# Placing the edge scatters, the zeroing and the group additions of a graph layer differently

**Profiler page.** The page is one execution under the profiler, slowest core; times in us unless marked ns, Lnnn a source line. Parts: engine busy times, 40 slices in busy tenths (PEclk is TensorE's granted clock), DMA queues, the critical chain, the costliest instruction groups (busy, mean ns, idle before and its releaser), DMA issues. The chain is left out here.

```text
span 1918.1 us, 29575 instructions
## 1 busy us (share of the span) xinstructions
PE 1734.7 (90%) x10116; PEld 957.1 (50%) x10116; DVE 1096.9 (57%) x2063; ACT 595.2 (31%) x816; POOL 500.0 (26%) x512
## 2 busy tenths in 40 slices
PE   7999999999999999999989999999939999999800
PEld 3454444444455544555545544444437766667500
DVE  6767868654576335676653312344447667776365
ACT  4432323222265301333221111001025556555311
POOL 2221121278645572000000000222221111111066
PEclk9999999999999999999999999999959999999955
DMA  5210101201110144111221111133168888888554
GB/s 226 81 55 23 45 23 45 78 23 44 45 44 22 36 147 131 44 44 63 85 76 54 60 44 44 66 125 105 55 263 286 302 307 310 300 302 304 213 180 146
DMA packets 68619, 232.38 MB, mean 121 GB/s; under 512 B 12352, under 2 KB 12608, under 8 KB 68544
## 3 DMA queue, kind: packets, MB, share of 16 engines
q1 hardware_dynamic: 39600, 141.80, 20.9%
q0 software_dynamic: 28944, 89.59, 13.4%
HBM read 187.02 MB, written 44.34 MB: 121 GB/s over the span
## 5 line engine op out<-in xcount | busy, mean ns | idle before, releaser
L755 PE MATMUL ps<-wslot,act_hi 128*128 128x512 f16 x1280 | 487.4, 381 | 4.3 <-DVE wslot L1442 1.8
L756 PE MATMUL ps<-wslot,act_hi 128*128 128x512 f16 x1280 | 487.2, 381 | 0.0
L757 PE MATMUL ps<-wslot,act_lo 128*128 128x512 f16 x1280 | 487.1, 381 | 0.0
L757 PEld LDWEIGHTS ps<-wslot,act_lo 128*128 128x128 f16 (+1 forms) x1280 | 125.7, 98 | 152.4 <-issue 2.5
L755 PEld LDWEIGHTS ps<-wslot,act_hi 128*128 128x128 f16 (+1 forms) x1280 | 125.7, 98 | 143.8 <-issue 5.1
L756 PEld LDWEIGHTS ps<-wslot,act_hi 128*128 128x128 f16 (+1 forms) x1280 | 125.7, 98 | 138.6 <-issue 1.9
L2022 DVE SCALAR_TENSOR_TENSOR wslot<-stage,wslot 128x1024 f16<-128x1024 f32 x128 | 152.9, 1223 | 52.9 <-ACT wslot L1398 52.4
L524 POOL DMA_INDIRECT bucket_rows<-pay,idx x157 | 166.6, 1061 | 49.6 <-issue 45.0
L1146 PE MATMUL ps<-xT_hi,wslot 128*128 128x256 f16 x544 | 149.0, 274 | 0.0
L1147 PE MATMUL ps<-xT_lo,wslot 128*128 128x256 f16 x544 | 149.0, 274 | 0.0
L1148 PE MATMUL ps<-xT_hi,wslot 128*128 128x256 f16 x544 | 148.9, 274 | 0.0
(11 more groups left out here) (299 smaller groups left out, 2915.8 us busy)
## 6 DMA issues: line engine op xcount, KB each, us to landing
stage<-in_weights SPq DMA_DIRECT2D x208, 512.0 KB, 4.9
moe_rows<-yo POOLq DMA_DIRECT2D x34, 512.0 KB
b_bc<-in_b SPq DMA_DIRECT2D x17, 512.0 KB, 6.3
xin<-in_x SPq DMA_DIRECT2D x10, 512.0 KB, 5.9
xin<-in_x POOLq DMA_DIRECT2D x10, 512.0 KB, 4.8
mixed<-mo POOLq DMA_DIRECT2D x10, 512.0 KB, 5.1
xm<-mixed POOLq DMA_DIRECT2D x10, 512.0 KB, 4.4
y<-yb POOLq DMA_DIRECT2D x10, 512.0 KB, 4.2
```

Source lines behind the costliest of these rows:

```text
L755: pe.matmul(ps[:, b, :], lh, w_at(s, pos, 0, 0, 512), start=(pos == 0), stop=False)
L756: pe.matmul(ps[:, b, :], lh, w_at(s, pos, 1, 0, 512), start=False, stop=False)
L757: m = pe.matmul(ps[:, b, :], ll, w_at(s, pos, 0, 0, 512), start=False, stop=(pos == KC - 1))
```

**Starting point.**

| quantity | value |
|---|---|
| median of three runs | 1922.56 us (1921.12 to 1923.18) |
| the profiled execution: time, span | 1919.62 us, 1918.1 us |
| TensorE busy, share of the span | 1734.7 us, 90% |
| VectorE busy | 1096.9 us, 57% |
| ScalarE busy | 595.2 us, 31% |
| GpSimd busy | 500.0 us, 26% |
| mean granted TensorE clock | 0.957 |

**Computes.**

```python
xn = _layernorm(x, axis=-1)                                  # x is 1250 x 1024
# linear attention: q, and k and v for K = 2
q = x + x @ Wq.T + bq
ks = x[None] + jnp.einsum('bnc,kdc->kbnd', x, Wk) + bk[:, None, None, :]
vs = x[None] + jnp.einsum('bnc,kdc->kbnd', x, Wv) + bv[:, None, None, :]
q, ks = _kernel(q), _kernel(ks)                              # silu + 0.5
q = q / (jnp.linalg.norm(q, axis=-1, keepdims=True) + 1e-06)
ks = ks / (jnp.linalg.norm(ks, axis=-1, keepdims=True) + 1e-06)
...
out = out @ Wo.T + bo
# GraphSAGE, 20000 edges, two layers
deg_inv = 1.0 / jnp.maximum(jax.ops.segment_sum(ones, edge_dst, num_segments=N), 1.0)
agg = jax.ops.segment_sum(h[edge_src], edge_dst, num_segments=h.shape[0])
return h @ W_self + (agg * deg_inv[:, None]) @ W_neigh + b
```

**Modification.** The scatters are spread 7, 2 and 6 to a step over the last key/value phase, the query stage and the Wo stage, instead of 8, 3 and 6; in the Wo stage all ten tiles have scatters instead of seven, and the table is read back behind the last one. `adj` is cleared by VectorE in z tiles 0 to 3 instead of by GpSimd at the start of the Wo stage. The groups begin with z tile 4, four pairs a tile (24 pairs), and go on with up to six pairs a self chunk, so that the last pair falls into the seventh of eight chunks. VectorE loads both bucket numbers at the head of a pair's step, and does each addition (of the pair two before) in front of the one-hots of its group. The z loops are unrolled. In the diff, removed code that the section on the kernel before shows is left out.

```diff
--- before.py
+++ after.py
@@ -48,7 +48,9 @@
 PAIRS = ((E + BUCKETS * (GP - 1)) // GP + 1) // 2
 GROUPS = 2 * PAIRS
 SPP = GROUPS * TG
-Z_PAIRS = 3
+Z_FIRST = 4
+Z_PAIRS = 4
+S_PAIRS = 6
 ROWS = P * SPP
 EXPERTS = 8
 FF = 512
@@ -57,15 +59,14 @@
 MOE_GROUPS = TOP * N // (2 * P) + EXPERTS
 MOE_TILES = 2 * MOE_GROUPS
 PLACED = -(-E // P)
-KV_PLACED = 8 * T
-Q_PLACED = 3 * (T + 3)
-WO_PLACED = 6
-assert KV_PLACED + Q_PLACED + WO_PLACED * (T - 3) >= PLACED > KV_PLACED + Q_PLACED
+KV_PLACED = 7 * T
+Q_PLACED = 2 * (T + 3)
+WO_PLACED = 6 * T
 SW = 256.0
 SX = 16.0
 SS = 4096.0
 COLS = [(0, 512), (512, 512), (1024, N - 1024)]
-assert GROUPS <= P and Z_PAIRS * T < PAIRS
+assert GROUPS <= P and Z_PAIRS * (T - Z_FIRST) + S_PAIRS * KC >= PAIRS
 
 
 
@@ -337,7 +338,7 @@
 
         def self_pairs(o):
 
-            return Z_PAIRS * T + (PAIRS - Z_PAIRS * T) * o // KC
+            return min(PAIRS, Z_PAIRS * (T - Z_FIRST) + S_PAIRS * o)
 
         def q_loop(eng, body):
 
@@ -567,7 +568,6 @@
             pool.wait_ge(S["lnT_lo"], T)
             for j in range(2):
                 pool.dma_start(xin[:, j, :], x_t[:, j, :]).then_inc(S[f"xin_in{j}"], 16)
-            pool.memset(adj[:], 0.0).then_inc(S["zeros_made"], 1)
 
             def wo_body(c, j, conv):
 
@@ -577,12 +577,6 @@
 
             def wo_load(c, j):
                 pool.dma_start(xin[:, j, :], x_t[:, c, :]).then_inc(S[f"xin_in{j}"], 16)
-
-            def wo_place(c):
-
-                n = KV_PLACED + Q_PLACED + WO_PLACED * c
-                for k in range(n, min(n + WO_PLACED, PLACED)):
-                    place(k)
 
             def table_load():
 
@@ -595,10 +589,12 @@
                 wo_body(c, c % 2, None)
                 if c < T - 2:
                     wo_load(c + 2, c % 2)
-                if c < T - 3:
-                    wo_place(c)
-                if c == T - 3:
-                    table_load()
+                n = KV_PLACED + Q_PLACED + WO_PLACED // T * c
+                for k in range(n, n + WO_PLACED // T):
+                    place(k)
+            for k in range(KV_PLACED + Q_PLACED + WO_PLACED, PLACED):
+                place(k)
+            table_load()
 
 
             with pool.Fori(0, KC // 2) as i:
@@ -963,16 +959,14 @@
 
                     pe.wait_ge(S["z_lo"], c - 1)
                 b = 4 - 4 * j
-                q = 0
                 for pos in range(KC):
                     m = nodes_unit([b, b + 1], tile_of(act_hi, c), tile_of(act_lo, c), [0, 1], PLAIN, [pos])
                     if pos == KC - 1:
                         m.then_inc(S["zp_ready"], 1)
-                    if pos not in (2, 6):
-                        group(Z_PAIRS * c + q // 2, (j + q // 2) % 2, q % 2)
-                        q += 1
-
-            chunk_loop(pe, z_body)
+                    if c >= Z_FIRST:
+                        group(Z_PAIRS * (c - Z_FIRST) + pos // 2, pos // 2 % 2, pos % 2)
+
+            steps_of(pe, z_body)
 
             pe.wait_ge(S["w_lo"], 8 * 8)
             pe.wait_ge(S["wo_biased"], T)
@@ -1006,7 +1000,7 @@
                                           start=(k == 0 and n_pass == 0), stop=(k == KC - 1 and n_pass == 2))
                         if k == KC - 1 and n_pass == 2:
                             m.then_inc(S["s_ready"], 1)
-                        if 3 * KC * (g - first + 1) <= (3 * k + n_pass + 1) * (last - first):
+                        if g < last and KC * (g - first + 1) * 3 <= (3 * k + n_pass + 1) * 2 * S_PAIRS:
                             group(g // 2, g // 2 % 2, g % 2)
                             g += 1
                 assert g == last
@@ -1306,20 +1300,25 @@
                 act.activation(counts[:, par].rearrange("p a n -> p (a n)"), ps[:, 6 + par, :], ACT.Copy)                    .then_inc(S["grp_copied"], 1)
 
             def z_body(c, j, conv):
-                copy_pair(Z_PAIRS * c, j)
+                if c >= Z_FIRST:
+                    copy_pair(Z_PAIRS * (c - Z_FIRST), 0)
                 if conv is not None and j == 0:
                     convert(7, conv, False)
-                copy_pair(Z_PAIRS * c + 1, 1 - j)
+                if c >= Z_FIRST:
+                    copy_pair(Z_PAIRS * (c - Z_FIRST) + 1, 1)
+                    copy_pair(Z_PAIRS * (c - Z_FIRST) + 2, 0)
                 act.wait_ge(S["zp_ready"], c + 1)
                 settle(act)
                 act.activation(z_hi[:, ds(c, 1), :].rearrange("p a d -> p (a d)"), banks(4 - 4 * j, 2), ACT.Copy,
                                scale=1.0 / SW).then_inc(S["z_hi"], 1)
-                copy_pair(Z_PAIRS * c + 2, j)
-
-            chunk_loop(act, z_body)
+                if c >= Z_FIRST:
+                    copy_pair(Z_PAIRS * (c - Z_FIRST) + 3, 1)
+
+            steps_of(act, z_body)
 
             for o in range(KC):
-                for pair in range(self_pairs(o), self_pairs(o + 1) - 1):
+                full = self_pairs(o + 1) - self_pairs(o) == S_PAIRS
+                for pair in range(self_pairs(o), self_pairs(o + 1) - (1 if full else 0)):
                     copy_pair(pair, pair % 2)
                 act.wait_ge(S["s_ready"], o + 1)
                 if o > 1:
@@ -1328,7 +1327,8 @@
                 settle(act)
                 act.activation(s0[:, o % 2, :], banks(3 - 3 * (o % 2), 3, N), ACT.Identity, scale=1.0 / (SW * SX),
                                bias=colv[:, 0, o:o + 1]).then_inc(S["s_biased"], 1)
-                copy_pair(self_pairs(o + 1) - 1, (self_pairs(o + 1) - 1) % 2)
+                if full:
+                    copy_pair(self_pairs(o + 1) - 1, (self_pairs(o + 1) - 1) % 2)
                 if o % 2 == 0:
                     convert(8, o // 2, False)
 
@@ -1787,32 +1787,42 @@
                 wo_body(2 * i + 1, 1, i - 1)
 
 
...
+            adj_of = adj[:].rearrange("p t (d n) -> p (t d) n", n=CH)
+
+            def one_hots(pair, h):
+                par = pair % 2
+                if pair > 1:
+                    dve.wait_ge(S["grp_ready"], 2 * pair + h - 3)
+                for t in range(TG):
+                    at = 2 * TG * pair + TG * h + t
+                    dve.tensor_scalar(src_1h[:, 2 * par + h, t, :], iota_d[:, 0:P], edges[:, at:at + 1, 0], None,
+                                      ALU.is_equal)
+                    m = dve.tensor_scalar(dst_1h[:, 2 * par + h, t, :], iota_d[:], edges[:, at:at + 1, 1], None,
+                                          ALU.is_equal)
+                m.then_inc(S["onehot"], 1)
+
+            def buckets_of(pair):
+                return [dve.value_load(block_i[0:1, g:g + 1], min_val=0, max_val=BUCKETS - 1)
+                        for g in (2 * pair, 2 * pair + 1)]
+
+            def add_group(pair, h, b):
+                if h == 0:
+                    dve.wait_ge(S["grp_copied"], pair + 1)
+                if 2 * pair + h > 0:
+
+                    dve.wait_ge(S["grp_added"], 2 * pair + h)
+                row = adj_of[:, ds(b, 1), :].rearrange("p a n -> p (a n)")
+                dve.tensor_tensor(row, counts[:, pair % 2, h, :], row, ALU.add).then_inc(S["grp_added"], 1)
+
+            def pair_step(pair):
+
+                late = buckets_of(pair - 2) if pair > 1 else None
                 for h in range(2):
+                    if pair > 1:
+                        add_group(pair - 2, h, late[h])
+                    if pair < PAIRS:
+                        one_hots(pair, h)
 
             def z_low(c, j):
                 dve.wait_ge(S["z_hi"], c + 1)
@@ -1821,32 +1831,34 @@
                     .then_inc(S["z_lo"], 1)
 
             def z_body(c, j, conv):
-                if isinstance(c, int) and c == 1:
+                if c < Z_FIRST:
+                    for t in range(3 * c, min(T, 3 * c + 3)):
+                        m = dve.memset(adj[:, t, :], 0.0)
+                    then(m)
+                if c == Z_FIRST:
+                    dve.wait_ge(S["table_in"], 16)
+                    dve.wait_ge(S["wo_x"], T)
                     for k in range(2):
                         dve.wait_ge(S[f"res_out{k}"], 16 * T // 2)
                 for q in range(Z_PAIRS):
-                    pair = Z_PAIRS * c + q
-                    one_hots(pair, (j + q) % 2)
-                    if q == 1 and not (isinstance(c, int) and c == 0):
+                    if c >= Z_FIRST:
+                        pair_step(Z_PAIRS * (c - Z_FIRST) + q)
+                    if q == 1 and c > 0:
                         z_low(c - 1, 1 - j)
-                    if isinstance(pair, int) and pair == 2:
-                        dve.wait_ge(S["zeros_made"], 4)
-                    if not (isinstance(pair, int) and pair < 2):
-                        add_pair(pair - 2, (j + q) % 2)
                 if conv is not None and j == 0:
                     convert(7, conv)
 
-            chunk_loop(dve, z_body)
+            steps_of(dve, z_body)
             for o in range(KC):
                 for pair in range(self_pairs(o), self_pairs(o + 1)):
-                    one_hots(pair, pair % 2)
```

(15 more changed lines are left out.)

**Forecast.** TensorE was taken to bound the kernel except for five waits on VectorE. Waits of 21.1 us, with slow clock together 24.7 us, less about 3 us, gave 1901 us, range 1892 to 1912 us.

**Outcome.** The edit saved 1.7% of the run time.

The changed kernel takes 1890.03 us (median of four runs, 1889.59 to 1890.56) against 1921.88 us before (four runs): the ratio is 0.9834, 95% interval 0.9817 to 0.9851, or 31.9 us less. The forecast was 1901 us with a range from 1892 us; the direction was right, the gain was half as large again. One of the four executions of the kernel with the scatters put back, further down, took 3241.55 us at a granted clock of 0.598 and is left out of that kernel's time.

The account below looks back on a forecast made before the run.

Parts of the forecast that it names:

- The key/value phase: Last key/value phase, L814: seven scatters a step ahead of the norm's root instead of eight remove most of 4.9 us.
- The start of the query stage: Start of the query stage, L765: two instead of three scatters a step shorten a TensorE wait of 3.5 us.
- The Wo stage and the start of the z stage: L755, L955: earlier stores take most of 3.3 us, a later table 4.5 us; slow clock returns up to 2 x 1.8 us.
- The last additions: Ahead of the degree product, L1021: additions made under the last self chunk remove a wait of 4.9 us.
- New waits: About 3 us taken off: GpSimd waits may partly stay; denser groups leave VectorE and ScalarE less room beside a conversion.
- The strongest way to the other side: Copy of 0.595 us before the next one-hots stops TensorE in 64 pairs: 38 us more, about 1937 us; slower 0.05.

**Why the prediction was wrong in size and right in direction.**

The main cause of the outcome: five places in which TensorE stood still were emptied, and each was worth more than its row in the table of waits. By the starts of the same instructions in both traces the last key/value phase gave 8.1 us, the start of the query stage 4.6 us, the Wo stage with the start of the z stage 11.5 us, and the end of the additions 8.7 us, while 3.3 us were given back in the denser stretch. The step that failed is the price of three of these stops. The forecast took the key/value waits (4.9 us), the start of the query stage (3.5 us) and the last additions (4.9 us) at their rows alone, 13.3 us, and they gave 21.4 us. It had put at nothing, without a reason, the slow clock behind these stops (1.5 and 1.7 us, and 1.7 us in a second dip whose cause stays open), a late weight conversion (2.0 us), and the 0.16 us of each stop that no row shows. Where it had added the slow clock, it came out right. In the traces the sum is about 8 us more than forecast; a further 2.2 us are the execution that was profiled before, which was 2.3 us faster than the median.

- **The key/value phase, 4.9 us forecast from seven instead of eight scatters a step ahead of the root: the mechanism was right, the size wrong.** Eight scatters and a root filled GpSimd's step of 11.76 us, and the root started 2.0 us after its sum was ready, so GpSimd set the pace. The seven stops cost 6.1 us between the starts of products. The conversion of the next weights was late behind them, 2.0 us more, a wait that the forecast did not count. The clock did not fall here.
- **The start of the query stage, 3.5 us forecast from scattering two instead of three times a step: near in amount by chance, wrong in cause.** With three scatters a step put back there alone, and seven kept in the key/value phase, the kernel took 1890.67 us, no change. With eight and three put back it took 1901.44 us. The late root was the backlog of the phase before; the stop of 3.6 us drew 1.5 us of slow clock after it, which I did not count here.
- **The Wo stage and the start of the z stage, 11.4 us forecast from clearing `adj` elsewhere and from asking for the table of edges four tiles later: right.** Here I had added the slow clock (0.91 in two stretches) to the waits. The Wo stage gave 5.3 us and the start of the z stage 6.2 us. With the clearing put back on GpSimd alone the kernel took 1897.29 us, and the Wo waits of 3.7 us were back. No run put the groups alone back to the first z tile, so the 6.2 us rest on the two traces.
- **The last additions, 4.9 us forecast from making them under the last self chunk: the term with the largest miss, 8.7 us.** The stop itself cost 5.1 us, and the degree product behind it ran at a granted clock of 0.57 (983 to 987 us), 1.7 us. A second dip, to 0.75 at 1015 to 1020 us, came behind twenty one-column products and did not come in the changed kernel, another 1.7 us. That the second dip is owed to the change is not shown. It was there again with five pairs a chunk, but also (0.76) in the two kernels with both additions behind the one-hots and the bucket loads ahead of or between them, in which nothing held up the degrees.
- **New waits, for which 3 us were taken off: right in amount.** Three stops of 0.87 us stand behind weight conversions of 2.35 us on VectorE. With the conversion in two halves they were gone, and the self chunks took 3.1 us less. The waits for GpSimd, which were part of the reason, did not stay.
- **The strongest way to the other side, 0.6 us of copy in each of 64 pairs: did not happen.** VectorE waited 32 us for copies, but TensorE did not wait for them. The reason given, one pair every three groups of TensorE's work, is not the schedule's: in the dense self chunks a pair is asked for every 2.55 us. The sum for this way should have read 1939 us (1901 and 38), not 1937.

What the forecast did not price is that the parts need each other. The scatters alone, on the kernel before, took 1937.12 us: TensorE stood 35.6 us until the table had come. The dense schedule with VectorE's old order, in which each bucket load stands right before its addition, took 1904.92 us: a pair then costs VectorE 2.69 us, more than the 2.55 us. VectorE's new order alone, on the kernel before, took 1918.22 us.

**What to carry to other kernels.**

Price a stop by the starts of the instructions around it, and look at the granted clock of the next microseconds: at the start of the query stage the row said 3.5 us of about 5.1, ahead of the degrees 4.9 us of 6.8. An engine that shows no idle time in front of a small instruction whose input has long been ready may set the pace of the stage, and its backlog can reach into the next one; here taking one scatter of eight out of its steps gave about 11 us. Before moving work that feeds a later stage, find the moment at which that stage first asks for it.

**What the runs showed of the hardware.**

A load of a register from SBUF is not free on VectorE, though no row shows it. Two loads right behind an addition that had waited left VectorE idle for 0.98 to 1.00 us in 40 steps; with four one-hots of 0.7 us in all to cover them, about 0.4 us were left in 39 steps. Between the two additions of a pair VectorE idled 0.15 us without a load and, in the old order, 0.76 us with one, so a load costs about 0.6 us there, an estimate from the two. Moving the two loads by four short instructions, with nothing else changed, was worth 29 us over the 64 pairs. The Trainium skill, "DMA: Bandwidth & Descriptors", section "Latency and other measured facts", states a floor of about 600 ns for a `tensor_load`. The 0.6 us agree with it if these loads are of that kind, which no run here shows.
